# First rotation weights ahead of the token transpositions, two warming matmuls fewer, and sines and cosines on two queues

**Trace summary.** The page is one execution under the profiler, slowest core; times in us unless marked ns, Lnnn a source line. Parts: engine busy times, 40 slices in busy tenths (PEclk is TensorE's granted clock), DMA queues, the critical chain, the costliest instruction groups (busy, mean ns, idle before and its releaser), DMA issues.

```text
span 163.6 us, 2451 instructions; the slowest of 8 cores (162.0 to 163.6 us)
## 1 busy us (share of the span) xinstructions
PE 155.6 (95%) x775; PEld 107.1 (65%) x775; DVE 119.3 (73%) x239; ACT 102.8 (63%) x197; POOL 101.3 (62%) x90
## 2 busy tenths in 40 slices
PE   5998999999999999999999999999998999999980
PEld 2356775775564747477455636987875888888970
DVE  3638999999596979789673872568587875699154
ACT  3076989989468776778585955617764491486021
POOL 5694778499679684799830330260069999997021
PEclk9999999999999999999999999999999999999997
DMA  4993451333130301213120234000047998000001
GB/s 126 244 276 131 129 156 35 85 128 95 63 120 20 98 0 33 87 30 104 53 92 1 83 115 129 2 0 2 20 115 264 298 400 318 14 4 0 0 0 66
DMA packets 7765, 16.10 MB, mean 98 GB/s; under 512 B 1156, under 2 KB 2632, under 8 KB 7752
## 3 DMA queue, kind: packets, MB, share of 16 engines
q1 hardware_dynamic: 7176, 14.76, 28.1%
q10 hardware_dynamic: 576, 1.18, 2.6%
HBM read 13.58 MB, written 0.85 MB: 88 GB/s over the span
## 4 chain that ended last, share of the span: by engine, by line
PE 68%; DMA 14%; issue 8%; POOL 3%; DVE 3%; ACT 2%; ACTq 1%; POOLq 0%; DVEq 0%; SPq 0%
PE ps_score L749 8%; PE ps_acc L763 7%; PE ps_score L750 7%; DMA tables_pack<-in_tables 7%; PE ps_guard L705 6%; PE ps_turn L705 4%; DMA k_b<-spill_gate 4%; PE ps_acc L970 3%; PE ps_acc L967 3%; PE ps_acc L968 3%; PE ps_guard L690 2%; PE ps_turn L690 2%; PE ps_turn L944 2%; PE ps_score L944 2%; PE ps_score L950 2%
## 5 line engine op out<-in xcount | busy, mean ns | idle before, releaser
L1089 DVE TENSOR_REDUCE rowmax<-ps_guard 128x1 f32<-128x512 f32 x34 | 22.7, 682 | 8.1 <-PE ps_guard L705 7.9
L1528 POOL TENSOR_TENSOR u_b<-rot_a,u_a 78x512 fp32r<-78x512 f32 x16 | 20.8, 1301 | 10.6 <-ACT u_a L1341 10.5
L1516 POOL TENSOR_TENSOR rot_a<-rot_a,rot_b 128x512 f32<-128x512 f32 x16 | 20.5, 1282 | 5.0 <-DVE rot_b L1085 4.8
L749 PE MATMUL ps_score<-u_a,k_a 128*128 128x512 f32 x56 | 23.0, 412 | 0.1
L750 PE MATMUL ps_score<-u_b,k_b 107*128 107x512 f32 x56 | 22.2, 396 | 0.0
L1582 POOL TENSOR_TENSOR u_b<-prob,u_a 128x512 fp32r<-128x512 f32 x12 | 15.2, 1296 | 10.0 <-ACT u_a L1467 9.8
L1089 DVE TENSOR_REDUCE rowmax<-ps_turn 128x1 f32<-128x512 f32 x30 | 19.9, 682 | 0.1
L1412 ACT ACTIVATE prob<-ps_score 128x512 f32<-128x512 f32 x28 | 16.5, 596 | 4.5 <-PE ps_score L750 4.0
L1412 ACT ACTIVATE over_vals<-ps_score 128x512 f32<-128x512 f32 x24 | 14.1, 594 | 7.2 <-PE ps_score L750 7.2
L763 PE MATMUL ps_acc<-prob,vhead 128*32 128x512 f32 x64 | 16.5, 604 | 0.0
L749 PEld LDWEIGHTS ps_score<-u_a,k_a 128*128 128x128 f32 x56 | 10.5, 188 | 6.6 <-issue 2.3
(11 more groups left out here) (270 smaller groups left out, 403.1 us busy)
## 6 DMA issues: line engine op xcount, KB each, us to landing
k_b<-spill_gate SPq DMA_DIRECT2D x6, 512.0 KB, 7.1
k_a<-spill_gate SPq DMA_DIRECT2D x5, 512.0 KB, 10.7
stage<-in_keys SPq DMA_DIRECT2D x8, 256.0 KB, 3.0
stage<-in_values SPq DMA_DIRECT2D x8, 256.0 KB, 3.1
u_b<-u_a SPq DMA_DIRECT2D x8, 112.0 KB
prob<-in_main SPq DMA_DIRECT2D x1, 643.0 KB, 11.0
tables_pack<-in_tables ACTq DMA_DIRECT2D x1, 512.0 KB, 10.7
spill_k<-u_b SPq DMA_DIRECT2D x2, 256.0 KB, 2.2
```

Of the source, the lines that this page charges most:

```text
L749: mm(o, k_a[:, slot(h), keys_at], u_a[:, slot(h), :], start=True, stop=False)
L1089: eng.tensor_reduce(rowmax[:, n // TICKS, n % TICKS:n % TICKS + 1], work["guard", n][0], X, ALU.max)\
L1516: eng.tensor_tensor(rot_a[:, h % 2, :], rot_a[:, h % 2, :], rot_b[:, h % 2, :], ALU.add)\
L1528: eng.tensor_tensor(u_b[0:D, slot(h), :], rot_a[0:D, h % 2, :], u_a[0:D, slot(h), :].bitcast(F32), ALU.subtract).then_inc(s["u_lo_done"], 1)
```

**Timings so far.**

- time, median of 3: 165.32 us (164.99 to 165.43)
- profiled execution, its own time: 165.42 us
- span of its slowest core (of all: 162.0 to 163.6): 163.6 us
- TensorE busy: 155.6 us, 95%
- VectorE busy: 119.3 us, 73%
- ScalarE busy: 102.8 us, 63%
- GpSimd busy: 101.3 us, 62%
- chain that ended last: TensorE 68%, DMA 14%, issue 8%
- of it, `tables_pack<-in_tables`: 7%
- transfer of the tables, 512 KB, issue to landing: 10.7 us

**Reference program.**

```python
x  = hidden_states                        # (8, 512, 128), one row of 8 per core
xn = layernorm(x)                         # no gain, no bias
s  = complex_attention(xn)                # one head, real and imaginary part
# the other branch, on xn again:
z = layernorm(xn) * g1 + b1
q, k, v = z @ wq, z @ wk, z @ wv          # 16 heads of 8
p  = concat(sin(ang), cos(ang)) @ wp      # relative positions
att = softmax((q k^T + q p^T shifted by i - j) * 8 ** -0.5)
src = xn + (att @ v) @ wo
# top 4 of 32 experts, relu, gated sum
f = src + moe(layernorm(src) * g2 + b2)
out = x + s * silu(f)
```

**Change tried.** The warming matmuls go from four to two. `turn_weights(0)` moves ahead of the transpositions on TensorE, and ahead of the copy of the transposed tokens on ScalarE. The pack of the tables, one transfer of 512 KB on the ScalarE queue, becomes two of 256 KB: the cosines at its old place, the sines on the SyncE queue between `back` and `main`.

```diff
-WARM = 4
+WARM = 2
@@ SyncE
-            for name, src in (("first", first_in), ("front", front_in), ("back", back_in), ("main", main_in),
-                              ("key_b", key_b_in), ("late", late_in)):
+            for name, src in (("first", first_in), ("front", front_in), ("back", back_in)):
+                eng.dma_start(packs[name], src).then_inc(s[f"{name}_in"], 16)
+            eng.dma_start(sin_u, tables_in[:, S:2 * S]).then_inc(s["tables_in"], 16)
+            for name, src in (("main", main_in), ("key_b", key_b_in), ("late", late_in)):
                 eng.dma_start(packs[name], src).then_inc(s[f"{name}_in"], 16)
@@ TensorE
             wait("first_in", 16)
+            wait("turn_in", 16)
+            turn_weights(0)
             for t in range(T):
                 wait("zn_ready", t + 1)
                 i = tr(ps_turn[:, 0, t * P:(t + 1) * P], zn[:, t, :], ident)
             i.then_inc(s["zT_ps"], 1)
-            wait("turn_in", 16)
-            turn_weights(0)
             wait("front_in", 16)
@@ VectorE
                     if h == 0:
-                        wait("tables_in", 16)
+                        wait("tables_in", 32)
@@ ScalarE
-            for name, src in (("turn", turn_in), ("key_a", key_a_in), ("tables", tables_in)):
+            for name, src in (("turn", turn_in), ("key_a", key_a_in)):
                 eng.dma_start(packs[name], src).then_inc(s[f"{name}_in"], 16)
+            eng.dma_start(cos_u, tables_in[:, 0:S]).then_inc(s["tables_in"], 16)
...
             wait("first_in", 16)
+            turn_weights(0)
             wait("zT_ps", 1)
             eng.activation(xfT[:, :], ps_turn[:, 0, :], ACT.Identity, bias=norms[:, 1:2], scale=norms[:, 0:1])\
                 .then_inc(s["xfT_ready"], 1)
-            turn_weights(0)
             query(0)
```

**Outcome.** The kernel now needs 2.5% more time.

| | before | after |
|---|---|---|
| time, median of 4 | 165.19 us (164.99 to 165.43) | 169.99 us (168.53 to 177.65) |
| ratio after to before | | 1.0252, 95% interval 1.021 to 1.0293 |
| profiled execution, its own time | 165.42 us | 169.73 us |
| span of its slowest core | 163.6 us (core 6) | 167.9 us (core 0) |
| spans of all its cores | 162.0 to 163.6 us | 161.6 to 167.9 us |

The change makes the kernel 2.5% slower. One of the four executions after, the 177.65 us, had one die at a granted clock of 0.89 to 0.90 and is left out of the ratio; the other three took 168.53, 169.73 and 170.24 us. The time is that of the slowest core, so the spans of all cores come first.

What follows compares the result with a forecast made beforehand. The start-up until VectorE's first multiplication by the tables was taken as deciding, with TensorE binding; minus 0.2 to 0.9 us on most cores, about zero with a late turn pack, taken as minus 0.4, gave 164.9 us (163.9 to 166.7).

Steps and rivals of the forecast that it cites:

- Time won at the first multiplication reaches the end: After VectorE first multiplies a rotated head by its tables, TensorE and VectorE are nearly always busy, so earlier gains should last.
- The tables land about 1 us earlier: Start-up transfers: cosine queue carries 256 KB less, sines go ahead of the 643 KB main pack; landing about 1 us earlier.
- The projection can start at about 9.0 us on core 6: TensorE start-up: with weight products ahead of the transpositions, the first query projection starts at about 9.0 us, against 9.16 before.
- Weights ahead of the transpositions win 0.2 to 0.9 us on most cores: TensorE start-up: the forecast's sum for most cores, minus 0.2 to 0.9 us, with weight products moved ahead.
- The sum: Start-up total: minus 0.2 to 0.9 us on most cores, about zero with a late turn pack; minus 0.4 us taken.
- About zero on a core with a late turn pack: Weight products wait for the turn pack, on core 1 until 7.4 us; there nothing is won.
- the way to the other side: TensorE idles from 5.1 us until the turn pack, speeds up late; multiplication about 1.3 us later, 166.6 us; slower: 0.30.

**Why the prediction was wrong.**

The prediction said 164.9 us, a little faster; measured were 169.99 us against 165.19, with a ratio of 1.0252 (1.021 to 1.0293).

**The main cause.** With two warming matmuls instead of four TensorE is done warming at 5.4 us, on some cores before it has come to its higher speed. On half the cores it then stands still until the turn pack lands, up to 7.2 us, and with the weights moved it stands still again, for about 1 us, until ScalarE has copied the transposed tokens. On some cores it stays at 1.2 GHz: on core 0 of the profiled execution until about 17 us, so that a pair of projection passes took 1.9 to 2.05 us instead of 1.0 to 1.1. Its first multiplication by a table started at 17.83 us, on the fastest core at 11.85 us, and the spans were 167.9 and 161.6 us. Of the 24 spans in the three executions that the ratio rests on, 6 were above 165.5 us, at least one in each; in all executions of the kernel before that a ratio rests on, the highest span was 164.4 us. The slowest of eight cores sets the time, so this rare case is the usual time.

The runs that show it: with four warming matmuls put back, the rest as after, no core of 80 was late and the kernel took 166.53 us. With two warming matmuls and nothing else changed from before it took 167.77 us. With one more matmul in the second standstill the kernel after took 167.3 us instead of 169.99, and with three warming matmuls 166.0 us. So the second standstill and the shorter warming are both shown as causes. What is not shown is how the part of the shorter warming divides between its smaller amount and the first standstill behind it. With the first weights made of the tile of ones, so that they need not wait for the turn pack, three of four executions still took 167.57 to 168.36 us; of the two late cores that were profiled there, one waited 0.67 us for another pack, and the other had come to the higher speed without a standstill and lost it around the second one.

The Trainium skill, page "TensorE: Matmul & The Clock Gate", section "What's actually happening", says of TensorE's clock that "the default state is throttled, and activity releases the throttle". The trace agrees as far as the two speeds go: a pair of the same passes took 1.71 us from start to start on the latest core and 0.85 us on the fastest. An interruption alone did not decide it: two cores that stood still for 0.72 and 1.41 us ahead of the weights ran at the higher speed behind it.

**Point by point.**

- *Time won at the first multiplication reaches the end.* Right for the late cores: 6.0 us there are 6.3 us in the span (core 0 against core 6). For gains of a microsecond it holds only roughly: on core 6 the multiplication came 1.0 us earlier than before and the span was 2.0 us shorter, on core 1 it came 1.05 us earlier and the span was 2.0 us longer.
- *The tables land about 1 us earlier.* Right in size over the eight cores: the tables were all there at 11.7 us on average before (10.7 to 12.8) and at 10.7 us after (10.4 to 11.2). On core 6, the latest before, it was 2.3 us earlier. It is worth nothing: the split alone took 165.18 us, ratio 0.9991 (0.997 to 1.0012). Only two of eight cores had waited for the tables; on the other six the first multiplication followed TensorE, and one of those, core 2, spanned 163.4 us against the 163.6 us of core 6, which had waited. I took the slowest core's chain for that of all. The Trainium skill, page "DMA: Bandwidth & Descriptors", section "Issuing engines are not separate DMA queues", says that transfers interleave on the same 16 engines whoever issues them. The trace agrees: each half of the tables took 6.7 to 8.6 us to land after the change, the whole 8.6 to 10.7 us before, so half the bytes took far more than half the time.
- *The projection can start at about 9.0 us on core 6.* It started at 8.50 us there, and the multiplication 1.0 us earlier. The gain of a core that keeps its speed was real.
- *Weights ahead of the transpositions win 0.2 to 0.9 us on most cores.* Not as put. On the six cores that kept the higher speed the first multiplication came, core by core, from 1.05 us earlier to 0.26 us later than before, and 0.2 us or more earlier on three of them. What win there was came with the shorter warming. With four warming matmuls the new order costs 1.2 us in all (166.53 us), because the weights (1.2 us) used to fill the time in which ScalarE copies the tokens, and now TensorE waits 1.11 us there. The sum did reckon with the copy (the 9.0 us on core 6, where TensorE had waited for the tokens), but set no price on the lost cover, which the shorter warming first has to win back.
- *About zero on a core with a late turn pack.* This is the step that failed. It held on two of the four cores whose weights waited for the pack (0.13 and 0.26 us later than before), and on the other two the multiplication came 4.5 and 5.2 us later. There its price was not zero but a late rise to the higher speed, and it was in the text only as the way to the other side, at 166.6 us and with 0.30 for slower. The mechanism was named rightly and mis-sized: I let it start the multiplication about 1.3 us later, and it was 4.6 us even against the latest multiplication of before (17.83 against 13.21 us). What was left out: the late turn pack itself puts the weights 1.8 us after the end of warming, all three projection pairs run at half speed and not one (2.6 us), and the second standstill keeps the speed down. The chance was mis-sized too: 6 of 24 spans were late, but one late core of eight is enough for the whole execution.

**What to carry to other kernels.**

Warming work is safest when it reaches without a break to the first work on the critical path and no break follows behind that; count the latest landing of the transfer that ends it, over all cores, and not the median. Before moving a filler off a place, ask what latency it hides there: here 1.2 us of matmuls hid a 0.8 us copy and kept TensorE busy too. Where the slowest core sets the time, look at the start-up of every core, since a state that one core in four falls into decides every execution.

**What the runs showed of the hardware that was not expected.**

- The higher speed can be lost again after a short break early on: weights at full speed at 6.1 us, a standstill of about 1 us, then a granted clock of 0.51 from 9.0 to 12.4 us and the projection pair at 2.00 us instead of 1.10.
- The granted clock read 1.00 on cores whose matmuls ran at half from the start; it showed the lower level only after a fall. Core 0 after: 1.00 from 11.8 to 17.2 us, with pairs of 1.9 to 2.05 us. From the start of a program the durations of equal matmuls are the safer reading.
- The amount of work alone does not fix the moment of the rise. After the change cores 0, 4, 6 and 7 did the same four passes in the same 3.78 us. Core 6 went on at 5.23 us at the higher speed. Core 4 went on at 5.23 us too, without a standstill, and its weights ran at the lower speed until about 7.6 us. Core 7 stood still for 0.72 us and went on at the higher speed, core 0 for 1.79 us and stayed at the lower for 10 us. How long or how dense the work must be is left open by these runs.
- A late fall was seen once: on core 1 after, which started early (first multiplication at 12.16 us), TensorE waited 1.80 us, until 29.9 us, for the transfer of the row maxima, and its granted clock was 0.50 from 30 to 32 us; the core ended at 165.1 us. Whether the change makes such waits more frequent was not tried.
